# First layer of a four-layer graph network: three of its four matrix leaps written as seven block products with seven-product (Strassen) combinations

**Profile.** One profiled execution on the slowest core, in us unless ns is written; L12 is line 12 of the kernel. 1 busy time (PEld: TensorE's weight loads), 2 busy tenths in 40 slices (PEclk: granted clock), 3 DMA queues, 4 the chain that ended last, 5 costly groups with the idle time before them and its releaser, 6 DMA issues.

```text
span 495.2 us, 6622 instructions; the slowest of 8 cores (494.5 to 495.3 us)
## 1 busy us (share of the span) xinstructions
PE 483.3 (98%) x2342; PEld 408.7 (83%) x2342; DVE 311.2 (63%) x823; ACT 226.4 (46%) x479; POOL 56.8 (11%) x84
## 2 busy tenths in 40 slices
PE   6999999999999999999999999999999999999996
PEld 4788999889899899898898997788888567878995
DVE  5878545454474555564454667866667897864676
ACT  5743222222152222262221524466555994776874
POOL 1000000000020000210000300300001874110004
PEclk9999999999999999999999999999999999999998
DMA  7502111131101201111000000004100400000001
GB/s 171 168 12 76 44 42 44 43 23 42 44 0 44 42 2 50 37 42 44 0 2 0 1 0 0 3 0 125 46 1 1 106 1 1 2 27 17 0 3 42
DMA packets 15929, 16.71 MB, mean 34 GB/s; under 512 B 1428, under 2 KB 11288, under 8 KB 15896
## 3 DMA queue, kind: packets, MB, share of 16 engines
q1 hardware_dynamic: 15896, 16.29, 12.6%
HBM read 15.23 MB, written 0.53 MB: 32 GB/s over the span
## 4 chain that ended last, share of the span: by engine, by line
PE 90%; DVE 6%; ACT 2%; issue 1%; DMA 1%; POOL 0%; POOLq 0%; DVEq 0%; ACTq 0%
PE banks L1684 17%; PE banks L1682 17%; PE banks L1683 17%; PE banks L1812 5%; PE banks L1811 5%; PE banks L1810 5%; PE banks L1711 4%; PE banks L1926 2%; PE banks L2173 2%; PE banks L1677 2%; PE banks L2115 1%; PE banks L2027 1%; PE banks L1980 1%; PE banks L2034 1%; ACT wide L902 1%
## 5 line engine op out<-in xcount | busy, mean ns | idle before, releaser
L1684 PE MATMUL banks<-Eh,Vl 128*128 128x384 f32 x192 | 64.3, 335 | 0.0
L1682 PE MATMUL banks<-Eh,Vh 128*128 128x384 f32 x192 | 64.3, 335 | 0.0
L1683 PE MATMUL banks<-El,Vh 128*128 128x384 f32 x192 | 64.2, 335 | 0.0
L1122 DVE TENSOR_TENSOR S<-banks,Cb 128x256 f32<-128x256 f32 x64 | 27.1, 423 | 37.5 <-PE banks L1684 37.5
L1684 PE MATMUL banks<-Mh,xl 128*128 128x512 f32 x128 | 50.1, 391 | 0.0
L1683 PE MATMUL banks<-Ml,xh 128*128 128x512 f32 x128 | 50.0, 391 | 0.0
L1682 PE MATMUL banks<-Mh,xh 128*128 128x512 f32 x128 | 49.9, 390 | 0.0
L591 ACT ACTIVATE S2h<-S 128x512 fp32r<-128x512 f32 (+1 forms) x19 | 10.7, 565 | 80.5 <-DVE xn L1124 80.5
L508 POOL TENSOR_TENSOR zrs<-zmv,mhalf 128x4 f32<-128x4 f32 (+2 forms) x20 | 19.1, 957 | 226.3 <-DVE zmv L949 198.4
L653 ACT ACTIVATE xn<-xn,znm,zrs 128x128 f32<-128x128 f32 x64 | 26.3, 483 | 35.7 <-DVE znm L1097 35.7
L591 ACT ACTIVATE Vh<-banks 128x512 fp32r<-128x512 f32 x32 | 19.2, 599 | 43.7 <-PE banks L1684 43.6
(11 more groups left out here) (300 smaller groups left out, 1114.9 us busy)
## 6 DMA issues: line engine op xcount, KB each, us to landing
xs<-in_x SPq DMA_DIRECT2D x16, 256.0 KB, 3.3
xsT<-in_xT SPq DMA_DIRECT2D x16, 256.0 KB, 3.7
LW<-in_lw SPq DMA_DIRECT2D x4, 512.0 KB, 7.4
adj_rows<-in_adj SPq DMA_DIRECT2D x4, 256.0 KB, 5.1
adjT<-in_adjT SPq DMA_DIRECT2D x1, 1024.0 KB, 9.8
adjm<-in_adj SPq DMA_DIRECT2D x1, 1024.0 KB, 6.8
rowb<-bounce SPq DMA_DIRECT2D x2, 256.0 KB, 5.7
spare<-xn SPq DMA_DIRECT2D x16, 32.0 KB, 1.8
```

The costliest lines, as they stand in the source:

```text
L1122: dve.tensor_tensor(S12[:, t, :, u, :], ps[:, bank, D:3 * D].rearrange("p (j d) -> p j d", j=2), Cb[:, t, D:3 * D].rearrange("p (j d) -> p ...
L1682: pe.matmul(dst, lh, rh, start=(k == 0), stop=False)
L1683: pe.matmul(dst, lh, rl, start=False, stop=False)
L1684: mm = pe.matmul(dst, ll, rh, start=False, stop=(k == len(pairs) - 1))
```

**Starting point.**

| | us |
|---|---|
| device time, median of 3 runs (lowest to highest) | 497.8 (497.34 to 498.35) |
| device time of the profiled execution | 497.13 |
| its span on the slowest core | 495.3 |
| busy in the span: TensorE matmul / VectorE / ScalarE / GpSimd | 483.3 / 311.2 / 226.4 / 56.8 |
| share of the chain that ended last: TensorE / VectorE / ScalarE | 90% / 6% / 2% |

**Computes.**

```python
x = _layernorm(x + L0(x, adj));  x = _layernorm(x + L1(x, adj))
x = _layernorm(x + L2(x, adj));  x = _layernorm(x + L3(x, adj))
# x: 16 x 512 x 128, adj: 512 x 512, all float32

def _L0_gnn_ref(x, adj_mx, alpha_train, w, d, fc_in_w, fc_in_b, vt):
    x0 = x
    h = jnp.einsum('bnd,ed->bne', x, fc_in_w) + fc_in_b
    alph = jax.nn.sigmoid(alpha_train)[:, None]
    w_eff = w * jnp.clip(d, 0.0, 1.0) @ w.T
    dt = jnp.float32(1.0 / 8)
    def euler_step(h, _):
        ax = jnp.einsum('nm,bmd->bnd', adj_mx, h)
        f = alph * 0.5 * (ax - h) + h @ w_eff - h + x0
        return (h + dt * f, None)
    h, _ = jax.lax.scan(euler_step, h, None, length=8)
    return h
```

**Patch.** For groups 0 to 2 each half of the leap is computed on a 2 x 2 split into blocks of 256 x 256 with seven block products in place of eight. A product is 2 x 2 tiles of weights in three high/low terms, so 12 matmuls of 256 columns, and a half is 84 of them. GpSimd forms four combinations of M^3 once (`mix_matrix`), and for each half the four combinations of the operand (`mix`), some low parts (`giant_low`) and three of the closing additions (`adds`). VectorE makes eight additions for each half and the other low parts, ScalarE the high parts. The row statistics of a group move from the end of its own turn to the next group's turn, between the evictions of `parts(2)`. The adjacency's transpose is loaded first to a borrowed buffer and a second time to its own. The last group keeps its leaps of 48 matmuls of 512 columns.

```diff
+        SEVEN = 2 * (GROUPS - 1)
+
+        def ops_before(h, half=0):
+
+            return 4 + 10 * h + 3 * half
+
...
+        def leap_quarter(h, half, i, j):
+
+            if half == 0:
+                return quarter(Cf, i, j)
+            return xn[:, 2 * i:2 * i + 2, h * GB:(h + 1) * GB, HD * j:HD * (j + 1)]
+
...
+        def quarters(bank):
+
+            return ps[:, bank, :].rearrange("p (t u e) -> p t u e", t=2, u=GB)
+
+        def quarter(v, i, j):
+
+            return v[:, 2 * i:2 * i + 2, j, :, :]
+
+        def part_quarter(k, i, j):
+
+            return S12[:, 2 * i:2 * i + 2, k, :, HD * j:HD * (j + 1)]
+
+        def giant(u):
+
+            return S12[:, :, 1, u, :].rearrange("p t (j e) -> p t j e", j=2)
+
...
+
+
+            sp.wait_ge(s["op_lo"], ops_before(GROUPS - 1))
+            sp.dma_start(adjT[:, :, :], ins["adjT"].rearrange("(t p) m -> p t m", p=P)).then_inc(s["ld_adjt"], 16)
...
+            def mix_matrix():
+
+                pool.wait_ge(s["m_lo"], 3 * NT)
+                for k in range(NT):
+                    pool.tensor_tensor(cube[:, k, :], Mh[:, 2, k, :].bitcast(F32), Ml[:, 2, k, :].bitcast(F32), ALU.add)\
+                        .then_inc(s["op_sum"], 1)
+                pool.wait_ge(s["op_sum"], 4)
+                a11, a12 = cube[:, 0:2, 0:2 * P], cube[:, 2:4, 0:2 * P]
+                a21, a22 = cube[:, 0:2, 2 * P:], cube[:, 2:4, 2 * P:]
+                pool.tensor_tensor(mixed[:, 0], a21, a22, ALU.add).then_inc(s["op_sum"], 1)
+                pool.tensor_tensor(mixed[:, 2], a11, a21, ALU.subtract).then_inc(s["op_sum"], 1)
+                pool.wait_ge(s["op_sum"], 5)
+                pool.tensor_tensor(mixed[:, 1], mixed[:, 0], a11, ALU.subtract).then_inc(s["op_sum"], 1)
+                pool.wait_ge(s["op_sum"], 7)
+                pool.tensor_tensor(mixed[:, 3], a12, mixed[:, 1], ALU.subtract).then_inc(s["op_sum"], 1)
+
+            def mix(at, block):
+
+                for k, (dst, a, b) in enumerate((((0, 0), (0, 1), (0, 0)), ((0, 1), (1, 1), (0, 1)),
+                                                 ((1, 1), (1, 1), (0, 0)), ((1, 0), (1, 0), (1, 1)))):
+                    pool.wait_ge(s["op_sum"], at + k)
+                    pool.tensor_tensor(block(*dst), block(*a), block(*b), ALU.subtract).then_inc(s["op_sum"], 1)
+
+            def mix_giant(h, u):
+
+                if u >= 2:
+                    pool.wait_ge(s["op_lo"], ops_before(h) + u - 1)
+                mix(sums_before(h) + (1, 6, 11, 17)[u], lambda i, j: S12[:, 2 * i:2 * i + 2, 1, u, HD * j:HD * (j + 1)])
+
+            def giant_low(high, low_part, h, u, k):
+
+                pool.wait_ge(s["op_hi"], highs_before(h) + k)
+                pool.tensor_tensor(low_part[:, :, :, u, :], giant(u), high[:, :, :, u, :].bitcast(F32), ALU.subtract)\
+                    .then_inc(s["op_sum"], 1)
+
+            def adds(h, half):
+
+                at = 16 * h + 8 * half
+
+                def end(i, j, other, reads):
+
+                    pool.wait_ge(s["eu_sum"], at + reads)
+                    q = leap_quarter(h, half, i, j)
+                    pool.tensor_tensor(q, q, other, ALU.add).then_inc(s["op_sum"], 1)
+
+                end(1, 0, common, 5)
+                end(0, 1, common, 7)
+                end(1, 1, common, 7)
+
+            def mix_leap(h):
+
+                pool.wait_ge(s["op_sum"], adds_before(h, 0) + 3)
+                pool.wait_ge(s["op_lo"], ops_before(h, 1) + 3)
+                mix(sums_before(h, 1), lambda i, j: quarter(Cf, i, j))
+
+            mix_matrix()
             pool.wait_ge(s["d_deg"], 3)
             pool.tensor_tensor(dg[:, 5, :], dg[:, 4, :], mhalf[:, 0:4], ALU.pow).then_inc(s["d_inv"], 1)
-            pool.wait_ge(s["u_cp"], 1 + NT)
-            pool.wait_ge(s["d_rowb"], 32)
-            pool.tensor_copy(tiles_of(drow), spread_columns(1)).then_inc(s["d_rowb"], 1)
-
-
-            for g in range(GROUPS):
+            for h in range(GROUPS - 1):
+                for u in range(2):
+                    giant_low(Xh, Xl, h, u, u + 1)
+                    mix_giant(h, u)
+                if h:
+                    row_power(h - 1, 0)
+                    row_power(h - 1, 1)
+                giant_low(Yh, Yl, h, 0, 4)
+                if h:
+                    row_power(h - 1, 2)
+                    row_power(h - 1, 3)
+                mix_giant(h, 2)
+                giant_low(Yh, Yl, h, 1, 5)
+                giant_low(Yh, Yl, h, 2, 6)
+                mix_giant(h, 3)
+                adds(h, 0)
+                mix_leap(h)
+                adds(h, 1)
+                if h == GROUPS - 2:
+                    pool.wait_ge(s["op_sum"], adds_before(h, 1) + 3)
+                    pool.wait_ge(s["u_cp"], 1 + NT)
+                    pool.wait_ge(s["d_rowb"], 32)
+                    pool.tensor_copy(tiles_of(drow), spread_columns(1)).then_inc(s["d_rowb"], 1)
+            for g in (GROUPS - 2, GROUPS - 1):
                 for t in range(NT):
-                    power(zrs[:, t, :], zmv[:, t, :, 1], s["ln_ag"], 4 * g + t + 1, s["ln_rs"])
+                    row_power(g, t)
...
+                def first_product(h, half):
+
+                    act.wait_ge(s["eu_mm"], 14 * h + 7 * half + 1)
+                    if h or half:
+                        act.wait_ge(s["op_sum"], adds_before(h - 1 + half, 1 - half) + 3)
+                    copy(common, quarters(6), "op_hi")
+
+                def leap_raw_hi(h, i, j, reads=0, adds=0):
+
+                    act.wait_ge(s["eu_mm"], 14 * h + 7)
+                    if reads:
+                        act.wait_ge(s["eu_sum"], 16 * h + reads)
+                    else:
+                        act.wait_ge(s["op_sum"], adds_before(h, 0) + adds)
+                    copy(quarter(Xh, i, j), quarter(Cf, i, j), "op_hi")
+
+                def leap_mix_hi(h, i, j, k):
+
+                    act.wait_ge(s["op_sum"], sums_before(h, 1) + k)
+                    copy(quarter(Yh, i, j), quarter(Cf, i, j), "op_hi")
...
+                def add(dst, bank, other, half, product, own=0):
+
+
+                    dve.wait_ge(s["eu_mm"], 14 * h + 7 * half + product)
+                    if own:
+                        dve.wait_ge(s["eu_sum"], 16 * h + 8 * half + own)
+                    dve.tensor_tensor(dst, quarters(bank), other, ALU.add).then_inc(s["eu_sum"], 1)
+
+                def seven(half):
+
+                    def at(i, j):
+                        return leap_quarter(h, half, i, j)
+
+                    def base(i, j):
+                        return part_quarter(0, i, j) if half == 0 else at(i, j)
+
+                    dve.wait_ge(s["op_hi"], highs_before(h, half) + (9, 8)[half])
+                    dve.tensor_tensor(at(0, 0), common, base(0, 0), ALU.add).then_inc(s["eu_sum"], 1)
+                    add(at(0, 0), 7, at(0, 0), half, 2, 1)
+                    add(at(0, 1), 0, base(0, 1), half, 3)
+                    add(common, 3, common, half, 4)
+                    add(at(1, 0), 4, base(1, 0), half, 5)
+                    add(at(1, 1), 4, base(1, 1), half, 5)
+                    dve.wait_ge(s["op_sum"], adds_before(h, half) + 1)
+                    add(common, 5, common, half, 6, 4)
+                    add(at(1, 0), 6, at(1, 0), half, 7, 5)
 
                 def total(t):
 
-                    dve.wait_ge(s["eu_mm"], 8 * h + t + 1)
...
                     between = {1: lambda: x_lo(0)} if now else {}
                     if g_before(h):
-                        between[0] = lambda: ln_b(h - 1, 3)
+                        def second_rows():
+                            if now:
+                                x_lo(0)
+                            ln_a(h - 1, 1)
+
+                        between = {0: lambda: ln_a(h - 1, 0), 1: second_rows, 2: lambda: ln_a(h - 1, 2)}
+                    if tail:
+                        raw_lo(0)
+                        raw_lo(1)
                     parts(h, 2, between)
                 if now:
                     v_lo(0, 0)
                 if before:
-                    s2_lo(h, 2)
+                    raw_lo(2)
+                    if g_before(h):
+                        ln_a(h - 1, 3)
                 if now:
                     v_lo(0, 1)
                     x_lo(1)
                     v_lo(0, 2)
+                if before and g_before(h):
+                    for t in range(NT):
+                        ln_b(h - 1, t)
                 if not before:
                     bias_sums()
                 if tail:
-                    parts(h, 3, {t: lambda t=t: s2_lo_tile(t - 1) for t in range(1, NT)})
-                    s2_lo_tile(NT - 1)
+                    parts(h, 3, {t: lambda t=t: raw_lo_tile(t - 1) for t in range(1, NT)})
+                    raw_lo_tile(NT - 1)
                 elif before:
                     parts(h, 3)
+                    raw_lo(3)
...
+                        elif t in (1, 2) and u in (0, 2) and h:
```

(213 more changed lines are left out.)

98 lines of the change are left out of this document (65 added, 33 removed).

**Effect.** Slower: a run takes 1.2% more time than it did.

The changed kernel takes 503.74 us (median of 5 runs, 503.27 to 504.86) beside 497.8 us before; the ratio is 1.0121 with a 95% interval of 1.0109 to 1.0132. The change makes it 1.2% slower.

A forecast was written before the change was run, and what follows sets the result against it. The prediction took TensorE to bound the kernel where the change acts, so only its pace and new gaps count. It summed 497.8 - 6 + 1.2 + 2, near 495, and predicted 495.2 us, range 491.8 to 501.5.

The forecast's parts named there:

- TensorE bounds the kernel, and 84 matmuls of 256 columns take 9.9 us where 48 of 512 took 10.88, so 6 us are saved.: Leap halves of groups 0 to 2: shorter matmuls at 0.118 us each remove 1.0 us in each of six, 6 us.
- VectorE waits for GpSimd's powers in the middle of its evictions, 0.6 us of gap in each of two groups, 1.2 us in all.: Between groups: GpSimd's 22 us of work just fits, but VectorE's waits for powers add 1.2 us over two groups.
- About 2 us in the last turn, from the moved statistics and a power.: Last turn: statistics and a 1.01 us power precede evictions feeding the last leap, TensorE having nothing else; adds about 2 us.
- The strongest way to the other side: Each group: GpSimd's strided passes run a third slower, evictions and operands come late, about 501 us; chance of slower 0.28.

**Why the prediction was wrong.**

The main cause of the slowdown is that GpSimd's eight passes of 128 x 512 that form the combinations of M^3 run at the same moment as VectorE's sums over the adjacency in group 0. A short VectorE pass with two SBUF operands that meets such a pass lasts nearly as long as it does: 1.15 us in place of 0.29. VectorE's first eviction comes 4.7 us late, TensorE stands still for 3.5 us, and on six of the eight cores its clock is then at 1.2 GHz for 3.4 us. These passes alone, added to the kernel before, made it 503.79 us from 498.01; moved behind the sums in the changed kernel, they brought it back to 498.04.

Step by step:

- *TensorE bounds the kernel, and 84 matmuls of 256 columns take 9.9 us where 48 of 512 took 10.88, so 6 us are saved.* The mechanism was right, the size a little off. They took 10.07 us, so six halves saved 4.9 us. The pace of 0.118 us had been read off four matmuls; over 84 it is 0.120. Twice 0.120 less the 0.227 of a matmul of 512 columns leaves a fixed part of 13 ns on each, and it eats 40% of the eighth that the arithmetic saves.
- *VectorE waits for GpSimd's powers in the middle of its evictions, 0.6 us of gap in each of two groups, 1.2 us in all.* The mechanism was right: on the slowest core VectorE waits 0.81 us for a power just before the evictions, and TensorE loses 0.8 us in each of the two middle groups. With some 0.1 us in each of three other stretches the term came to 1.9 us.
- *The combinations of M^3.* They were not in the sum at all, and this step failed. They are formed once, off TensorE's path and long before they are needed, and so looked free. I did not ask what GpSimd does to its neighbour meanwhile. On the slowest core it cost 5.3 us: 3.6 of gap and 1.6 of half clock.
- *About 2 us in the last turn, from the moved statistics and a power.* That VectorE's work makes the last evictions late was right, but the term was less than half of the 4.3 us that it measured. In the kernel with the combinations moved, leaving out three of four statistics of the group concerned made the turn 4.2 us shorter. Two things were missing from the term. Two low parts (operand less its rounded high part) ran beside GpSimd's additions and took 2.83 us in place of 1.3, and the gap of 2.5 us that came of it all dropped the clock, 1.7 us more. With the combinations moved and these low parts taken off GpSimd's additions as well, the kernel took 495.68 us in place of 498.04.
- *The strongest way to the other side: GpSimd a third slower beside a busy VectorE, its chain overrunning in each group, 501 us.* This named the right pair of engines and the wrong victim. GpSimd's additions, combinations and low parts grew by at most 15% on average, single passes to 1.75 us, and its combinations came in time. VectorE's subtraction with both operands in SBUF grew from 0.69 to 0.97 us on average and to 1.8 at worst. In the middle groups VectorE mostly had the room for that; in group 0 and in the last turn it had none.

With the measured terms the sum is 497.8 - 0.5 - 4.9 + 1.9 + 5.3 + 4.3 = 503.9 us, beside the 503.74 measured. It lies 8.9 us above the forecast sum of 495.0: 5.3 are the term that was left out, 2.3 the last turn, 1.1 the smaller saving, 0.7 the gaps, less 0.5 for the start, which differs between the two traces without having been changed. The terms are read on the slowest core of one trace each.

The Trainium skill, in the page "SBUF — State Buffer", section "SBUF: two separate sides", says that VectorE and GpSimd have one pair of ports in common and that it is "an exclusive lock, not a bandwidth split": a VectorE pass with two SBUF inputs and a GpSimd pass that reads SBUF exclude each other for the whole instruction. The traces agree, within the 0.15 us: a pass of 0.29 us ended within 0.15 us of the end of the GpSimd pass of 1.3 us that it met, the subtraction that reads PSUM kept its 683 ns, and the reduction over one operand its 2.27 us.

Two things stay open: why TensorE's waits in the two middle groups vary between 0.5 and 2.2 us from core to core and from kernel to kernel, and why the clock falls behind the same gap on some cores and not on others.

**What to carry to other kernels.**

Work put on an idle GpSimd is not free where VectorE is about to release TensorE's banks: price each short VectorE pass with two SBUF operands there at the length of the GpSimd pass that it can meet (1.15 us for 0.29 here), and put the GpSimd work where VectorE reads PSUM or has slack. This holds for work done only once at the start, too. A gap in a stream of matmuls costs itself, and the gaps of 2.5 and 3.5 us of these runs cost most cores 1.6 us or more of slow clock behind them, while one of 1.0 us cost only itself. As the slowest core sets the time, count the drop in. Splitting matmuls into shorter ones gives back less than the arithmetic: with 13 ns fixed on each, seven products in matmuls of 256 columns, in place of eight in matmuls of 512, saved 7.4% (10.07 us for 10.88) and not 12.5%.

**What the runs showed of the hardware that was not expected.**

- A VectorE pass of 128 x 128 with two SBUF operands took 1.14 to 1.22 us beside GpSimd passes of 1.30 to 1.33 us, and 0.28 to 0.29 us without them. Even a pass of 128 x 4 took 1.05 us there, and 0.17 before.
- GpSimd's passes of 128 x 512 with two inputs took 1.27 to 1.46 us on average by group, 1.75 us at worst, and 1.27 us in the kernel before. VectorE's passes of 0.29 us became four times as long, so the toll is paid mostly by its short passes.
- After a gap of TensorE of 3.5 us, with the engine full before it, the granted clock was 0.50 for 3.4 us on six of the eight cores and stayed at 1.00 on the other two. After a gap of 2.4 to 2.5 us it did so on seven of eight. With the combinations added to the kernel before, it fell again on six of eight behind 3.5 us, on one of them for 6.8 us. After a gap of 1.0 us it stayed at 1.00 on all eight.
